# A conditioning MLP, the roots of three norms and the last two blocks' results, scheduled and routed differently in a two-layer mixture-of-experts kernel

## The chip, the cores and the metric

One core of a Trainium2 chip. The metric is the time of one execution in device microseconds; the kernel before took 790.74 us (median of three, 790.68 to 792.28).

## The reference

`x` is (32, 128, 128) in float32: 32 batches of 128 tokens with 128 features. Two layers are added to it, each a conditioning and a feed-forward part:

```
x = x + L0_ffn(L0_cond(x, cond_512))
x = x + L1_ffn(L1_cond(x, ids, cond_512, cond_64, fside))
```

`L0_cond` turns x into keys by a matrix whose rows are scaled per batch, attends within each token among 16 heads of 8 features, and projects back in the same way. `L0_ffn` routes each token over 16 experts by cosine logits, mixes the experts' q, k and v projections with the routing weights, attends over the tokens, and mixes 16 output projections. `L1_cond` is

```
h = ln(ln(x, pw_g[id], pw_b[id]), cp_g[id2], cp_b[id2]);  t, s = ln(x, table rows)
m, n, r = x + mlp_ln(each of three condition vectors)      # one row per batch
cat = [w0*h, w1*t, w2*m, w3*n, w4*r, w5*s];  out = ln(silu(cat @ int_W1 + b1) @ int_W2 + b2)
```

where `mlp_ln` is silu, a second linear layer and a layer norm. `L1_ffn` sends each token to the best two of 8 experts (gate and up of 256, silu, down) and adds both results, weighted.

## The kernel before, in words

The tokens are 8 blocks of 512. Every engine has its own instruction list, written out over a common step number `g`; engines meet only through semaphores (a `Signal` names the steps that an engine has done), so an engine may run ahead of the others until it waits. `due(g, X, f)` runs `f` for the block whose step X falls on g (a block every 16 steps), `cond_due(g, X, f)` does so for the second layer's blocks, which begin at the steps `COND_AT`, and `tile_at` for the tiles of 128 expert rows, one a step from step 150 on, 71 in all.

*First layer, steps 0 to 127.* Each step is one expert of one block: DVE makes z (the input times one routing weight, three steps ahead, L1201), ACT rounds it (`round_z`, L1798), POOL takes the remainder (`split_z`, L2041), and PE multiplies both with three projections (L672 to L679) and does three matmuls of an output projection (L731 to L733), which ACT weighs (`terms`, L1848) and DVE sums. Beside that, in half of the steps, POOL makes two products of the heads' attention a step (L2035) and DVE sums them (L1088).

*The conditioning MLP, steps 89 to 96 (`MLP` is 89).* The three MLPs of the condition vectors are small: PE's first layer (`cond_first`), ACT's Silu (`cond_hidden`, L1864), PE's second layer (`cond_second`, L747), DVE's normalisation (`cond_norm`, L1250 to L1268: three adds of the bias, statistics, aggregation, an inverse root by three Newton steps, three results, all in SBUF after the adds), PE's transposes (`cond_turned`, L754), ACT's copies, `cond_base` (L761) and `cond_bias` (L767). DVE also adds three weight slabs (`cond_sum`), copies six table pieces into the zeroed `tabT`, and at step 98 casts the tables (`cond_tables`, twenty instructions).

*Second layer.* Per block there are three norms (`STATS1`, `STATS2`, `STATS3`): DVE takes statistics (L1319, L1323), POOL makes the inverse root (`inverse_root`, L2061 to L2066), and ACT applies it one step later (`normalised_x`, `normalised_pn`, `normalised_out`, L1879 to L1893). POOL also writes each block's rows, sorted by expert, to DRAM by eight indirect DMAs (`sort`, L2106), and the weighted result of every tile (`spread_results`, L2123). Within a step POOL does split_z, attention products, gathers, the roots, the spread, then the sorts. The first tile's load waits for the sorts of block 3.

*Tiles and the end.* SP loads a tile's rows (`load_tile`, L2218) four steps ahead; PE transposes it (L599), multiplies gate and up (L915) with weights that DVE fetched (L1569), ACT and DVE make the hidden rows (L1953, L1579), PE multiplies down (L927), ACT weighs (L1959), POOL spreads. SP loads the results of blocks 0 to 5 (`load_parts`, 512 KB each, L2229) from step 210 on, between tile loads, once the first 55 tiles have landed; DVE adds them to `x1` (`add_result`, L1587, two adds a block) every second step from 214 on, and SP stores (L2235). Blocks 6 and 7 are loaded, added and stored once the last tile's spread has landed, the loads and stores on SP too.

Of the kernel before, what the change touches and what calls it, by code (L numbers as in the profile page):

```python
# [14 lines left out]
P = 128  # L15
# [145 lines left out]
ADD_A, ADD_B = LOAD_A + 4, TILES_AT + MTILES + 4  # L161
# [8 lines left out]
def build(nc, ins, out, ctx):  # L170
# [38 lines left out]
    p1 = whole("p1", [P, 1833])  # L209
# [51 lines left out]
    def scratch(name, shape, byte):  # L261
# [32 lines left out]
    mlp_b2 = [p1[0:NBATCH, 1416 + 128 * i:1544 + 128 * i] for i in range(3)]  # L294
    pcol = {n: p1[:, 1800 + i:1801 + i] for i, n in enumerate(
        ("int_b1", "int_g", "int_be", "b1_0", "b1_1", "b1_2", "g_0", "be_0", "g_1", "be_1", "g_2", "be_2"))}
    cp_bT, tm_bT, ms_bT = p1[:, 1812:1817], p1[:, 1817:1822], p1[:, 1822:1825]
# [8 lines left out]
    mlp_mv = at(H, 1, "mlp_mv", [NBATCH, 3, 2])  # L306
    mlp_var = at(H, 1, "mlp_var", [NBATCH, 4, 3])
# [71 lines left out]
                                                "pm64", "pm32", "p2")}  # L379
# [13 lines left out]
    parts_loaded = [semaphore(f"parts_loaded{k}") for k in range(GROUP)]  # L393
    out_written = semaphore("out_written")
# [42 lines left out]
    cond_dve = signal("cond_dve", *numbered(("o", 3), ("bn", 3), ("ag", 3), "eps", "seed",  # L437
                                            ("n", 9), ("z", 3), "wx0", "wx", "base", ("t", 6), "bias", ("hi", 4),
                                            ("tmp", 4), ("lo", 4), "b2zero", "b2hi", "b2tmp", "b2lo", "marks", "filled"))
    mixed_act, cond_act = signal("mixed_act", *numbered(("w", 6))), signal("cond_act", *numbered(("h", 3), ("T", 3)))  # L440
    tab_zeroed = signal("tab_zeroed", "tabT", "bias")
# [30 lines left out]
    x_added = signal("x_added", "first", "second")  # L472

# [121 lines left out]
    def _(e):  # L595
# [168 lines left out]
        def cond_bias():  # L764
            w.wait_ge(*cond_dve.at(0, "t5"))
# [49 lines left out]
        def mix_x(b):  # L815
            w.wait_ge(*cond_dve.at(0, "wx"))
# [115 lines left out]
        for g in range(FIRST, END):  # L932
# [52 lines left out]
    def _(e):  # L985
# [257 lines left out]
        def cond_sum():  # L1243
            w.wait_ge(*keys_pe.at(NBLK - 1, "keys"))
            w.wait_ge(*mixed_act.at(0, "w5"))
            e.tensor_tensor(Wx, W1[:, 2, :], W1[:, 3, :], ALU.add).then_inc(*cond_dve.up(0, "wx0"))
            w.wait_ge(*cond_dve.at(0, "wx0"))
            e.tensor_tensor(Wx, Wx, W1[:, 4, :], ALU.add).then_inc(*cond_dve.up(0, "wx"))

        def cond_norm():  # L1250
            s = cond_dve
            w.wait_ge(*cond_pe.at(0, "second"))
            for i in range(3):
                e.tensor_tensor(mlp_o[:, i, :], bank[6][0:NBATCH, 128 * i:128 * i + 128], mlp_b2[i],
                                ALU.add).then_inc(*s.up(0, f"o{i}"))
            w.wait_ge(*s.at(0, "o2"))
            for i in range(3):
                e.bn_stats(mlp_st[:, i, :], mlp_o[:, i, :]).then_inc(*s.up(0, f"bn{i}"))
# [4 lines left out]
            e.tensor_scalar(mlp_var[:, 0, :], mlp_mv[:, :, 1], 1e-5, None, ALU.add).then_inc(*s.up(0, "eps"))  # L1263
            w.wait_ge(*s.at(0, "eps"))
            rsqrt(s, 0, "n", mlp_var[:, 0, :], *(mlp_var[:, 1 + i, :] for i in range(2)))
            for i in range(3):
                e.tensor_scalar(mlp_o[:, i, :], mlp_o[:, i, :], mlp_mv[:, i, 0:1], mlp_var[:, 0, i:i + 1],
                                ALU.subtract, ALU.mult).then_inc(*s.up(0, f"z{i}"))  # L1268

        def cond_base():  # L1270
            s = cond_dve
            w.wait_ge(*cond_pe.at(0, "base"))
            e.tensor_scalar(base, bank[6][:, 0:NBATCH], pcol["int_b1"], None, ALU.add).then_inc(*s.up(0, "base"))
            w.wait_ge(*tab_zeroed.at(0, "tabT"))
            n = 0
            for k, (src, at_, width) in enumerate(((cp_bT, 0, 5), (tm_bT, 0, 5), (ms_bT, 5, 3))):
                for o in (0, LO):
# [1096 lines left out]
```

## Time and profile before

| | |
|---|---|
| median of three runs | 790.74 us (790.68 to 792.28) |
| the profiled execution | 787.59 us, its span 785.8 us |
| busy PE / DVE / POOL / ACT | 649.0 / 616.6 / 553.5 / 518.5 us |
| mean granted clock of PE | 0.967 |
| DMA | 100.65 MB, mean 128 GB/s |

The page's line of busy tenths, PE in 40 slices of 19.6 us:

```profile
PE   2132787999999999999789999997776888879982
```

Three parts can be told apart: a start with little for PE, the first layer with PE at nine tenths or more and a dent in its twentieth slice, and from the 27th on the second layer, where no engine is full until the tiles alone are left. PE's clock has two levels; a granted clock of 1.0 is the higher one.

### The profile page before, as it was taken

The numbers are of one execution on the slowest core, as the hardware profiler recorded it, in microseconds if no ns is written. First come the engines' busy times: TensorE is split into PE (matmuls) and PEld (weight loads), VectorE is DVE, ScalarE is ACT, GpSimd is POOL, SyncE is SP. The second block draws the span as 40 slices with busy tenths as digits, with TensorE's granted clock in tenths as the row PEclk, the third lists the DMA queues.
The fourth block names the chain that finished last, engine by engine and source line by source line (L and its number), as shares of the span: only waits on it lengthen the run. The fifth ranks groups of instructions, "written<-read, shape, count | busy, mean of one in ns | idle before, by whom it ended". The sixth has DMA issues, their size and how long they took to land.

```text
span 785.8 us, 12948 instructions
## 1 busy us (share of the span) xinstructions
PE 649.0 (83%) x3376; PEld 516.6 (66%) x3376; DVE 616.6 (78%) x1607; ACT 518.5 (66%) x1460; POOL 553.5 (70%) x561
## 2 busy tenths in 40 slices
PE   2132787999999999999789999997776888879982
PEld 1020564877877878878578767775554776869981
DVE  2998987889999999999978754664566857686774
ACT  4354444677888888887557778768677655545651
POOL 3887799798796996987945555576156277777772
PEclk9999999999999999999989999999889999999997
DMA  7601686758667758587368676306011231233366
GB/s 224 227 1 55 121 189 135 181 155 144 165 142 156 154 125 164 144 141 163 95 126 192 168 143 152 109 18 229 21 55 45 76 98 51 63 94 86 105 190 221
DMA packets 91784, 100.65 MB, mean 128 GB/s; under 512 B 8496, under 2 KB 67152, under 8 KB 91584
## 3 DMA queue, kind: packets, MB, share of 16 engines
q1 hardware_dynamic: 85856, 86.71, 46.7%
q0 software_dynamic: 5856, 13.12, 5.3%
q8 instruction: 28, 0.46, 0.2%
q14 instruction: 44, 0.36, 0.2%
HBM read 66.36 MB, written 33.44 MB: 127 GB/s over the span
## 4 chain that ended last, share of the span: by engine, by line
PE 41%; POOL 21%; DVE 15%; ACT 10%; issue 9%; DMA 3%; SPq 1%; DVEq 0%; POOLq 0%; ACTq 0%
POOL av_l L2035 10%; POOL zl_l L2041 5%; PE bank L672 5%; PE bank L673 5%; PE bank L679 5%; PE bank L915 5%; PE bank L599 3%; ACT terms L1848 3%; PE bank L927 2%; PE bank L731 2%; PE bank L733 2%; PE bank L732 2%; DVE sc_l L1047 2%; POOL sorted L2106 2%; DVE osum_l L1088 2%
## 5 line engine op out<-in xcount | busy, mean ns | idle before, releaser
L2041 POOL TENSOR_TENSOR zl_l<-z_l,zh_l 128x512 fp32r<-128x512 f32 x128 | 164.6, 1291 | 66.9 <-ACT zh_l L1798 66.5
L1848 ACT ACTIVATE terms<-bank,w_out_l 128x128 f32<-128x128 f32 x512 | 164.6, 505 | 44.4 <-PE bank L733 42.8
L2035 POOL TENSOR_TENSOR av_l<-sc_l,kd_l 128x512 f32<-128x512 f32 x126 | 151.4, 1223 | 18.8 <-ACT sc_l L1740 11.1
L672 PE MATMUL bank<-zh_l,wqkvhi_l 128*128 128x512 f32 x384 | 156.2, 407 | 7.3 <-ACT zh_l L1798 5.8
L673 PE MATMUL bank<-zh_l,wqkvlo_l 128*128 128x512 f32 x384 | 153.3, 399 | 0.0
L679 PE MATMUL bank<-zl_l,wqkvhi_l 128*128 128x512 f32 x384 | 115.1, 408 | 9.8 <-POOL zl_l L2041 9.6
L1798 ACT ACTIVATE zh_l<-z_l 128x512 fp32r<-128x512 f32 x128 | 85.1, 665 | 33.8 <-DVE z_l L1201 23.8
L1201 DVE TENSOR_TENSOR z_l<-bank,w_all_l 128x512 f32<-128x512 f32 x128 | 86.8, 679 | 13.9 <-POOL zl_l L2041 11.2
L679 PEld LDWEIGHTS bank<-zl_l,wqkvhi_l 128*128 128x128 f32 x384 | 70.8, 190 | 32.8 <-POOL zl_l L2041 16.9
L672 PEld LDWEIGHTS bank<-zh_l,wqkvhi_l 128*128 128x128 f32 x384 | 73.4, 191 | 27.5 <-issue 10.4
L1088 DVE TENSOR_REDUCE osum_l<-av_l 128x32 f32<-128x512 f32 x128 | 82.3, 676 | 9.6 <-POOL av_l L2035 9.4
L2123 POOL DMA_INDIRECT planes<-res_l,dest_l x71 | 70.6, 994 | 25.9 <-issue 15.9
L915 PE MATMUL bank<-xt_l,wg_l 128*128 128x128 f32 x568 | 78.7, 283 | 7.8 <-DVE wg_l L1569 7.0
L673 PEld LDWEIGHTS bank<-zh_l,wqkvlo_l 128*128 128x128 f32 x384 | 73.6, 192 | 15.9 <-issue 0.7
L915 PEld LDWEIGHTS bank<-xt_l,wg_l 128*128 128x128 f32 x568 | 71.5, 197 | 14.3 <-DVE wg_l L1569 10.9
L731 PE MATMUL bank<-wohi_l,oh_l 128*128 128x512 f32 x128 | 63.4, 495 | 6.6 <-ACT terms L1848 6.4
L1240 DVE TENSOR_REDUCE x<-terms 128x128 f32<-128x1152 f32 x32 | 43.1, 1346 | 20.0 <-ACT terms L1848 20.0
L1579 DVE TENSOR_TENSOR hT_l<-sg_l,bank 128x256 f32<-128x256 f32 x71 | 29.8, 419 | 35.7 <-ACT sg_l L1953 21.7
L1953 ACT ACTIVATE sg_l<-bank 128x256 f32<-128x256 f32 x71 | 27.4, 385 | 38.8 <-PE bank L915 38.0
L733 PE MATMUL bank<-wohi_l,ol_l 128*128 128x512 f32 x128 | 51.6, 403 | 0.0
L2061 POOL TENSOR_SCALAR rstd_l<-mean_var_l 128x4 f32<-128x4 f32 x24 | 7.1, 296 | 62.7 <-DVE mean_var_l L1323 61.9
L732 PE MATMUL bank<-wolo_l,oh_l 128*128 128x512 f32 x128 | 51.2, 400 | 0.0
(295 smaller groups left out, 1445.8 us busy)
## 6 DMA issues: line engine op xcount, KB each, us to landing
w_all_l<-w_rows SPq DMA_DIRECT2D x128, 256.0 KB, 3.9
sorted<-zero_row SPq DMA_DIRECT2D x30, 585.0 KB, 8.2
xs_l<-sorted SPq DMA_DIRECT2D x71, 65.0 KB, 2.1
pw_rows<-pw_row_l SPq DMA_DIRECT2D x32, 128.0 KB, 2.7
pw_l<-pw_rows SPq DMA_DIRECT2D x8, 512.0 KB
parts_l<-planes SPq DMA_DIRECT2D x8, 512.0 KB, 5.4
w_ff_l<-in_w_ff SPq DMA_DIRECT2D x8, 384.0 KB, 6.0
xT_l<-in_xT SPq DMA_DIRECT2D x8, 256.0 KB, 4.2
```

Of the source, the lines that this page charges most:

```text
L672: e.matmul(bank[i], wqkv[0][:, k, i, :], zh[n % RING], start=k == 0, stop=False)
L673: e.matmul(bank[i], wqkv[1][:, k, i, :], zh[n % RING], start=False, stop=False)
L679: ins_ = e.matmul(bank[i], wqkv[0][:, k, i, :], zl[n % RING], start=False, stop=k == E0 - 1)
L731: e.matmul(ob, hi, wo[0][:, es, :], start=True, stop=False)
L915: ins_ = e.matmul(bank[1 + t % 2][:, col(i)], wg[t % 2][:, col(i)], xt[t % 2], start=True, stop=True)
L1088: e.tensor_reduce(osum[:, j, HD * h0:HD * (h0 + QH)].rearrange("p (h d) -> p h d", d=HD), av[n % 4].rearrange("p (h d s) -> p h d s", s=HE ...
L1201: e.tensor_tensor(z[n % 3], bank[3], w_all[n % W_RING], ALU.mult).then_inc(*z_made.up(n, "z"))
L1798: e.activation(zh[n % RING], z[n % 3], ACT.Copy).then_inc(*z_rounded.up(n, "z"))
L1848: e.activation(terms[four // 2][:, :, n % 8], ob[:, col(i)], ACT.Copy, bias=0.0, scale=w_out[b % 2][:, j, n:n + 1]).then_inc(*out_act.up(b ...
L2035: e.tensor_tensor(dst, p, v, ALU.mult).then_inc(*av_made.up(av_count(b, n)[0], "av"))
L2041: e.tensor_tensor(zl[n % RING], z[n % 3], zh[n % RING].bitcast(F32), ALU.subtract).then_inc(*z_split.up(n, "z"))
L2123: e.indirect_dma_start(planes, bass.IndirectOffsetOnAxis(ap=dest[:, t:t + 1], axis=0), res[t % RES_RING], None).then_inc(res_written[t % R ...
```

## The change

Conditioning MLP: the second layer and all that follows it come one or two steps later; the bias is added in one instruction in PSUM, and each instruction of the Newton chain has at least one operand in PSUM; `cond_sum` moves to POOL as `sum_weights` at step 98; `tabT` is put together on the host and loaded; `cond_tables` yields after nearly each instruction and runs five a step. POOL: the three roots are made one step later, ahead of the attention products and of the step's spread. End: adds of blocks 0 to 5 come every third step from 215 on, their stores too (the last two behind SP's half loads), and blocks 6 and 7 are loaded and stored in two halves each, one from SP's queue, one from ACT's.

```diff
-ADD_A, ADD_B = LOAD_A + 4, TILES_AT + MTILES + 4
+ADD_A, ADD_B = LOAD_A + 5, TILES_AT + MTILES + 7
...
+    mlp_bank = bank[6][0:NBATCH, 0:384].rearrange("p (i o) -> p i o", i=3)
+    mlp_mv = bank[6][0:NBATCH, 384:390].rearrange("p (i k) -> p i k", i=3)
+    mlp_xp, mlp_yp, mlp_a = (bank[6][0:NBATCH, 392 + 4 * i:395 + 4 * i] for i in range(3))
...
@@ PE: mix_x, and the steps
-            w.wait_ge(*cond_dve.at(0, "wx"))
+            w.wait_ge(*prep_pool.at(0, "wx"))
-            if g == MLP + 1:
+            if g == MLP + 2:
                 cond_second()
-            if g == MLP + 3:
+            if g == MLP + 4:
                 cond_turned()
-            if g == MLP + 4:
+            if g == MLP + 6:
                 cond_base()
-            if g == MLP + 6:
+            if g == MLP + 8:
                 cond_bias()
...
@@ DVE: cond_norm
-            for i in range(3):
-                e.tensor_tensor(mlp_o[:, i, :], bank[6][0:NBATCH, 128 * i:128 * i + 128], mlp_b2[i],
-                                ALU.add).then_inc(*s.up(0, f"o{i}"))
+            e.tensor_tensor(bank[6][0:NBATCH, 0:384], bank[6][0:NBATCH, 0:384], mlp_b2, ALU.add).then_inc(*s.up(0, "o"))
...
-            e.tensor_scalar(mlp_var[:, 0, :], mlp_mv[:, :, 1], 1e-5, None, ALU.add).then_inc(*s.up(0, "eps"))
-            w.wait_ge(*s.at(0, "eps"))
-            rsqrt(s, 0, "n", mlp_var[:, 0, :], *(mlp_var[:, 1 + i, :] for i in range(2)))
+            e.tensor_copy(mlp_mean, mlp_mv[:, :, 0]).then_inc(*s.up(0, "mean"))
+            for k, to in enumerate((mlp_xp, mlp_x)):
+                e.tensor_scalar(to, mlp_mv[:, :, 1], 1e-5, None, ALU.add).then_inc(*s.up(0, f"eps{k}"))
...
+            for k in range(3):
+                e.scalar_tensor_tensor(out=mlp_a, in0=mlp_y, scalar=-0.5, in1=mlp_yp, op0=ALU.mult,
+                                       op1=ALU.mult).then_inc(*s.up(0, f"a{k}"))
...
+                e.tensor_tensor(mlp_b, mlp_a, mlp_x, ALU.mult).then_inc(*s.up(0, f"b{k}"))
...
@@ DVE: the late adds, and the steps
+        def add_late(b):
+            s = half_added
+            for i in range(2):
+                cs, js = slice(TILES * b + 2 * i, TILES * b + 2 * i + 2), slice(2 * i, 2 * i + 2)
+                w.wait_ge(*((half_loaded[b - EARLY_BLOCKS], 16) if i else (parts_loaded[b % GROUP], 32)))
+                for k, step in enumerate(("first", "second")):
+                    e.tensor_tensor(x1[:, cs, :], x1[:, cs, :], parts[b % GROUP][:, js, k, :], ALU.add).then_inc(
+                        *s.up(b - EARLY_BLOCKS, f"{step}{i}"))
...
-                if g == (ADD_A + 2 * b if b < EARLY_BLOCKS else ADD_B):
-                    finish(add_result(b))
+                if g == min(ADD_A + 3 * b if b < EARLY_BLOCKS else ADD_B, ADD_B):
+                    if b < EARLY_BLOCKS:
+                        finish(add_result(b))
+                    else:
+                        add_late(b)
@@ ACT: load_half and store_half as on SP, after its last step
+        for b in range(EARLY_BLOCKS, NBLK):
+            load_half(b, 1)
+        for b in range(EARLY_BLOCKS, NBLK):
+            store_half(b, 1)
@@ POOL
+            cond_due(g, STATS3 + 1, root_out)
+            cond_due(g, STATS1 + 1, root_x)
+            cond_due(g, STATS2 + 1, root_pn)
             for c in weights_due(g):
                 weight(c)
...
-            cond_due(g, STATS3, root_out)
-            cond_due(g, STATS1, root_x)
-            cond_due(g, STATS2, root_pn)
+            if g == MLP + 9:
+                sum_weights()
             t = tile_at(g, DOWN + 1)
             if t >= 0:
                 spread_results(t)
@@ SP
+        def load_half(b, i):
+            for k in range(RES_RING):
+                w.wait_ge(res_written[k], 16 * ((MTILES - 1 - k) // RES_RING + 1))
+            w.wait_ge(*x_added.at(b - GROUP, "second"))
+            first = PAD_ROWS + 2 * b * BLK
+            e.dma_start(parts[b % GROUP][:, 2 * i:2 * i + 2, :, :].rearrange("p t k d -> p (t k d)"),
+                        planes[first:first + 2 * BLK, :].rearrange("(p n) d -> p (n d)", p=P)[
+                            :, 4 * P * i:4 * P * (i + 1)]).then_inc(parts_loaded[b % GROUP], 16)
+        def store_half(b, i):
+            rows = slice(TILES * b + 2 * i, TILES * b + 2 * i + 2)
+            w.wait_ge(*half_added.at(b - EARLY_BLOCKS, f"second{i}"))
+            e.dma_start(out[rows, :, :].rearrange("b p d -> p b d"), x1[:, rows, :]).then_inc(out_written, 16)
...
+                e.dma_start(tabT, ins["tabT"]).then_inc(loaded["tabT"], 16)
...
-                if g == LOAD_A + 2 * b + 6:
+                if g == LOAD_A + 3 * b + 8:
                     store(b)
         for b in range(EARLY_BLOCKS, NBLK):
-            load_parts(b)
+            load_half(b, 0)
+        for b in range(EARLY_BLOCKS):
+            if LOAD_A + 3 * b + 8 >= END:
+                store(b)
         for b in range(EARLY_BLOCKS, NBLK):
-            store(b)
-        e.wait_ge(out_written, 16 * NBLK)
+            store_half(b, 0)
+        e.wait_ge(out_written, 16 * (NBLK + NBLK - EARLY_BLOCKS))
```

## Rows read from the trace of the kernel before

**Rows 1.** Busy us by stretch: PE, PEld, DVE, ACT, POOL; clock, DMA share, GB/s.
```profile
380.00:400.00 20.00, 13.33 (x49) 9.58 (x47) 19.40 (x39) 9.41 (x28) 14.86 (x13) 0.83 0.33 84
...
440.00:460.00 20.00, 20.00 (x91) 15.72 (x90) 14.87 (x33) 15.26 (x42) 9.79 (x13) 1.00 0.82 170
```

**Rows 2.** Timeline of PE around the MLP: start, us, instruction, idle before and its releaser.
```profile
383.46 0.84 PE L747 MATMUL bank<-p,mlp_h_l 128*32 128x128 f32 x6 [2.61 <-ACT mlp_h_l L1864]
...
393.92 0.52 PE L754 MATMUL bank<-const,mlp_o_l 32*128 32x32 f32 x3 [3.82 <-DVE mlp_o_l L1267]
...
400.71 0.83 PE L761 MATMUL bank<-mlp_T_l,p 128*128 128x32 f32 x6 [0.95 <-ACT mlp_T_l L1870]
```

**Rows 3.** Chain of waits, 370 to 445 us: start, us, what.
```profile
371.21 0.23 PE bank L673
...
395.17 0.43 PE bank L673
```

**Rows 4.** Timeline of DVE, the MLP's normalisation.
```profile
385.66 0.61 DVE L1254 TENSOR_TENSOR mlp_o_l<-bank,p 32x128 f32<-32x128 f32 x3
...
387.34 3.79 DVE L1263 TENSOR_SCALAR mlp_var_l<-mlp_mv_l 32x3 f32<-32x3 f32 x1
...
393.02 0.84 DVE L1267 TENSOR_SCALAR mlp_o_l<-mlp_o_l,mlp_mv_l,mlp_var_l 32x128 f32<-32x128 f32 x3
```

**Rows 5.** Timeline of POOL at the MLP and at roots and sorts.
```profile
389.86 1.25 POOL L2041 TENSOR_TENSOR zl_l<-z_l,zh_l 128x512 fp32r<-128x512 f32 x1
...
590.32 0.24 POOL L2061 TENSOR_SCALAR rstd_l<-mean_var_l 128x4 f32<-128x4 f32 x1 [6.15 <-DVE mean_var_l L1323]
...
603.74 0.96 POOL L2106 DMA_INDIRECT sorted<-yx,pos_l  x1 [0.31 <-issue]
...
625.12 0.90 POOL L2061 TENSOR_SCALAR rstd_l<-mean_var_l 128x4 f32<-128x4 f32 x1 [1.80 <-DVE mean_var_l L1323]
```

**Rows 6.** Timeline of DVE, first and last of the router's 15 Newton instructions.
```profile
424.56 0.16 DVE L1096 TENSOR_SCALAR bank<-bank 128x4 f32<-128x4 f32 x1
...
426.75 0.16 DVE L1112 SCALAR_TENSOR_TENSOR rv_l<-rv_l,bank 128x4 f32<-128x4 f32 x1
```

**Rows 7.** Page, costliest groups: form and count, busy, mean ns, idle before.
```profile
L1201 DVE TENSOR_TENSOR z_l<-bank,w_all_l 128x512 f32<-128x512 f32 x128 | 86.8, 679 | 13.9 <-POOL zl_l L2041 11.2
...
L1088 DVE TENSOR_REDUCE osum_l<-av_l 128x32 f32<-128x512 f32 x128 | 82.3, 676 | 9.6 <-POOL av_l L2035 9.4
```

**Rows 8.** Timeline of DVE and ACT ahead of the first tile.
```profile
586.62 0.16 DVE L1417 TENSOR_SCALAR yx<-r_l 128x4 f32<-128x4 f32 x1
...
606.64 1.65 ACT L1885 ACTIVATE pn_l<-pn_l,rstd_l 128x128 f32<-128x128 f32 x4 [0.16 <-POOL rstd_l L2066]
...
609.71 0.28 ACT L1947 ACTIVATE xt_l<-bank 128x128 f32<-128x128 f32 x1 [0.28 <-PE bank L599]
```

**Rows 9.** Waits, 735 to 786 us: total, times, longest.
```profile
PE bank L599 <- DMA xs_l<-sorted: 1.6, 3, 0.7
...
PE bank L915 <- DVE wg_l L1569: 1.3, 2, 0.9
...
PE bank L927 <- DVE hT_l L1579: 0.7, 1, 0.7
```

**Rows 10.** Chain of waits at the end: last spread and first load of parts.
```profile
773.55 2.78 DMA planes<-res_l,dest_l
...
776.72 3.50 DMA parts_l<-planes
```

**Rows 11.** Timeline at the end.
```profile
771.00 2.86 DVE L1587 TENSOR_TENSOR x<-x,parts_l 128x512 f32<-128x512 f32 x4
...
771.76 1.48 POOL L2123 DMA_INDIRECT planes<-res_l,dest_l  x1 [0.30 <-issue]
...
771.97 0.37 ACT L1959 ACTIVATE res_l<-bank,xs_l 128x128 f32<-128x128 f32 x1 [1.08 <-PE bank L927]
```

**Rows 12.** Waits, 600 to 707 us.
```profile
ACT h_l L1893 <- POOL rstd_l L2066: 9.0, 4, 3.6
```

More of the change, by code:

```diff
@@ L208, in build @@
     aw = whole("aw", [P, 6])
-    p1 = whole("p1", [P, 1833])
+    p1 = whole("p1", [P, 1812])
     tabs_raw = whole("tabs_raw", [P, 3, P])
@@ L393, in build @@
     parts_loaded = [semaphore(f"parts_loaded{k}") for k in range(GROUP)]
+    half_loaded = [semaphore(f"half_loaded{b}") for b in range(EARLY_BLOCKS, NBLK)]
     out_written = semaphore("out_written")
@@ L764, in cond_bias @@
         def cond_bias():
-            w.wait_ge(*cond_dve.at(0, "t5"))
+            w.wait_ge(loaded["tabT"], 16)
+            w.wait_ge(*cond_dve.at(0, "base"))
             for k, i in enumerate((0, 1, 5)):
@@ L1274, in cond_base @@
[L1274 to L1277, printed above, removed]
-                    e.tensor_copy(tabT[:, k, o + at_:o + at_ + width], src).then_inc(*s.up(0, f"t{n}"))
-                    n += 1
+            e.tensor_scalar(base, bank[6][:, 0:NBATCH], pcol["int_b1"], None, ALU.add).then_inc(*cond_dve.up(0, "base"))
         def cond_bias():
             w.wait_ge(*cond_pe.at(0, "bias"))
-            w.wait_ge(*tab_zeroed.at(0, "bias"))
+            w.wait_ge(*prep_pool.at(0, "bias"))
@@ L1629, in _ @@
             finish(route)
-            if g == MLP + 2:
+            if g == MLP + 3:
                 cond_norm()
-            if g == MLP + 3:
-                cond_sum()
-            if g == MLP + 5:
+            if g == MLP + 7:
                 cond_base()
-            if g == MLP + 7:
+            if g == MLP + 9:
                 cond_bias()
             if g == TABLES:
-                cond_tables()
+                tables = cond_tables()
+            step(tables, 5)
             norm_3, norm_2, norm_1 = cond_due(g, STATS3, norm_out), cond_due(g, STATS2, norm_pn), cond_due(
@@ L1996, in _ @@
                 cond_hidden()
-            if g == MLP + 4:
+            if g == MLP + 5:
                 cond_copied()
@@ L2049, in scale_values, with bias_zeroed, sum_weights @@
                 *vals_pool.up(b, "scaled"))
-        def tables_zeroed():
+        def bias_zeroed():
             w.wait_ge(*keys_pe.at(NBLK - 1, "keys"))
-            e.memset(tabT, 0.0).then_inc(*tab_zeroed.up(0, "tabT"))
-            e.memset(bias_raw, 0.0).then_inc(*tab_zeroed.up(0, "bias"))
+            e.memset(bias_raw, 0.0).then_inc(*prep_pool.up(0, "bias"))
+        def sum_weights():
+            w.wait_ge(*mixed_act.at(0, "w5"))
+            e.tensor_tensor(Wx, W1[:, 2, :], W1[:, 3, :], ALU.add).then_inc(*prep_pool.up(0, "wx0"))
+            w.wait_ge(*prep_pool.at(0, "wx0"))
+            e.tensor_tensor(Wx, Wx, W1[:, 4, :], ALU.add).then_inc(*prep_pool.up(0, "wx"))
         def inverse_root(b, made, s, pre, sets):
@@ L2219, in load_tile, with load_half @@
                 xs_loaded[t % XS_RING], 16)
+        def load_half(b, i):
+            for k in range(RES_RING):
+                w.wait_ge(res_written[k], 16 * ((MTILES - 1 - k) // RES_RING + 1))
+            w.wait_ge(*x_added.at(b - GROUP, "second"))
+            first = PAD_ROWS + 2 * b * BLK
+            e.dma_start(parts[b % GROUP][:, 2 * i:2 * i + 2, :, :].rearrange("p t k d -> p (t k d)"),
+                        planes[first:first + 2 * BLK, :].rearrange("(p n) d -> p (n d)", p=P)[
+                            :, 4 * P * i:4 * P * (i + 1)]).then_inc(parts_loaded[b % GROUP], 16)
         def load_parts(b):
@@ L2230, in load_parts, with store_half @@
                 "(p n) d -> p (n d)", p=P)).then_inc(parts_loaded[b % GROUP], 16)
+        def store_half(b, i):
+            rows = slice(TILES * b + 2 * i, TILES * b + 2 * i + 2)
+            w.wait_ge(*half_added.at(b - EARLY_BLOCKS, f"second{i}"))
+            e.dma_start(out[rows, :, :].rearrange("b p d -> p b d"), x1[:, rows, :]).then_inc(out_written, 16)
         def store(b):
@@ L2336, in layout @@
     ins["tabs"], ins["ids"] = tabs, ids
+    tabT = np.zeros((P, 3, LO + 8), np.float32)
+    for o in (0, LO):
+        for i, (name, at_) in enumerate((("cp_b", 0), ("tm_b", 0), ("ms_b", 5))):
+            rows_ = f[pre + name]
+            tabT[:, i, o + at_:o + at_ + len(rows_)] = rows_.T
+    ins["tabT"] = tabT
     place = 2 * np.arange(NTOK).reshape(NBLK, P, TILES).transpose(1, 0, 2).reshape(P, -1)
```

64 lines of the change are left out of this document (42 added, 22 removed).

## The prediction, made before the changed kernel ran

> **What bounds the kernel now.** I read the page first, then the busy time by stretches, then the timeline of each engine where PE is not full, and last the chain of waits at the end. PE sets the pace through most of the span: between 440 and 460 us it is busy for all 20.00 us, but between 380 and 400 only 13.33 of 20, and there its granted clock is 0.83 [rows 1]. A second place where it waits is the last tiles, for their rows and for DVE [rows 9]. So there are two places to gain, each with its own limit: the small conditioning MLP around 380 to 401 us, and the end. Between them, from 560 to 707 us, POOL's order is the limit in places.
>
> The MLP stretch: PE stops three times, 2.61 us ahead of the second layer (L747), 3.82 us ahead of the transposes (L754) and 0.95 us ahead of L761 [rows 2]: 7.4 us. After the second stop its matmuls come every 0.43 us where they came every 0.23 before [rows 3], that is at the lower of its two clock levels, for one step of twelve 512-column matmuls: 12 x 0.20 = 2.4 us. Together 9.8 us. The long stop ends with DVE's normalisation, and in that the reader should see one instruction: L1263, three numbers per partition, lasts 3.79 us and ends at 391.13 [rows 4], where POOL's subtraction ends at 391.11 [rows 5]. It stood behind POOL's work, with nothing but SBUF operands. The same kind of chain with one PSUM operand in each instruction (the router's Newton steps, 15 instructions) ran from 424.56 to 426.91, 2.35 us, each about 0.16 [rows 6].
>
> **The change part by part.**
> *Normalisation and its steps.* The second layer moves one step later, so the table load and the Silu ahead of it lie beside a whole PE step: the 2.61 goes. The normalisation moves a step with it. PE would then be at L754 at 390.1 (393.92 less its wait of 3.82) - 2.6 + one more step of 2.8 (12 x 0.23) = 390.3. DVE was at the normalisation at 385.66 [rows 4]; now it first does that step's z and its two reductions, 0.68 + 2 x 0.68 by the page's means [rows 7], so it begins at 387.7. Its new cost: add, statistics and aggregation 1.68 as now (385.66 to 387.34; from PSUM, one add for three), the Newton chain 2.35 plus 0.1 for the copied mean, and 0.84 for the three results [rows 4, 6]: 5.0, against 8.2 now. It ends at 392.7, so PE still waits 2.4. The 0.95 at L761 goes, since that step now has two PE steps ahead of it. Whether the clock falls on a 2.4 wait: it did not after the 2.61 one (PE's next steps ran at 0.23), it did after 3.82; I take that it holds. Gain 9.8 - 2.4 = 7.4. Bounds: 5.0 if the clock falls all the same, 9.8 if DVE arrives in time.
>
> *Work taken off DVE.* The two sums of weights go to POOL, the six copies into tabT become one load on SP's queue (60 KB, behind which the spread weights are queued; SP otherwise waits for z), and the table casts come five a step instead of twenty at once. I count these at nothing: DVE is three z ahead of PE, and PE was full at 440 to 460 whatever DVE did. If that cover were gone, the sums alone would cost POOL two instructions at a quarter of its 1.25 us ones [rows 5], and the rest can only help DVE. Bounds -1 to +1.
>
> *Inverse roots one step later on POOL, ahead of that step's spread.* In the present order POOL stands at a root until DVE's statistics are there, with sorts and spreads of the same step queued behind it: 6.15 us at 590.32 and 1.80 us at 625.12 [rows 5]. Now these go first. At 590.32 two sorts of block 3, whose last input DVE writes at 586.8 [rows 8], fit in the wait; one is 0.96 + 0.31 [rows 5], so the last of the eight, at 603.74 now, comes 2.5 us earlier, and with it the first tile. But ACT is almost on the path: it copies the first tile at 609.71 after waiting only 0.28, and only PE's part, the transposes behind the normalisation that ended at 608.29 [rows 8] and stand behind the tile's in PE's list, moves by about 1.2 (from 609.5). I take 1.2; bounds 0.3 and 2.5. Later roots come after one spread and one sort more, 2.5 us, but POOL is then also one such pair ahead, so they fall at the same time. What stays is that POOL ends this stage one pair ahead. While PE projects (400 to 527), splitting z no longer stands behind a root; PE has little idle there: 0.5, bounds 0 and 1.
>
> *The end.* The first part loads wait for the spread of tile 54, and the last tile loads are queued behind them on SP; with POOL 2.5 us ahead both come earlier, and PE's three waits for tiles, 1.6 us [rows 9], go. Of the adds (1.43 a block [rows 11]) four ran between the last tiles, now two (every third step instead of every second). Those four made PE wait 1.3 + 0.7 = 2.0 [rows 9]; add 0 was hidden by a late tile and no longer is, so I let the two cost 1.0 each. Loop: 3.6 - 2.0 = 1.6. The last result is ready at 772.34, but its spread starts at 773.55, because the one before it lasted 1.48 [rows 10, 11]; with POOL ahead 0.5 of that 1.2 stays: 0.7. From the landing at 776.33 to the end are 9.45 us: a load of 3.50, four adds of 2.86 together, a store [rows 10, 11]. In halves the last store is 128 KB, not 256, and the first add can start on half a block; against it stand eight adds instead of four, twenty semaphore waits on ACT too, and stores 4 and 5, which SP now issues after its half loads. I take 0.5; bounds -1 (those stores delay the halves) and +1.5 (half of the load and the store's smaller part). Sum of the end 2.8; bounds -1.2 (below) and 5.
> The trace before has no load that ACT issues. By the Trainium skill (DMA: Bandwidth & Descriptors, Issuing engines are not separate DMA queues) transfers from SP and ACT run on the same DMA engines and interleave, so two queues give no bandwidth; by it the 0.5 would be 0 and the sum 11.4. No row here shows it.
>
> Sum: 7.4 + 1.2 + 0.5 + 2.8 = 11.9. The profiled execution took 787.59 (span 785.8 and 1.8 around it); it is 3.15 under the median of the three timed ones, 790.74, and I take the same difference there: 778.8.
>
> **The rivals.**
> 1. *DVE becomes the bound in the MLP stretch, or the clock falls again.* For it: DVE is busy 19.40 of 20 there [rows 1]. Then only what leaves DVE counts, 8.2 - 5.0 = 3.2 and the two sums of about 2, so 5.2 instead of 7.4: 781.0. Against it: 3.65 of those 19.40 is the blocked L1263, and the reductions end two steps later.
> 2. *Adds hold back the last spreads.* Adds 2 to 5 now stand in one block of eight instructions behind the last tile, 8 x 0.715 = 5.7 us. If POOL can't issue beside them, the last spread waits for their end, some 4.0 us later than I put it: end 2.8 - 4.0 = -1.2, in all 7.9, 782.8. For it: the spread beside the four adds at 771.00 took 1.48 where others take 0.96 [rows 5, 11]. Against it: it was lengthened by 0.5 and not held until the adds ended at 773.86. The Trainium skill (SBUF — State Buffer, SBUF: two separate sides) has the rule behind this: POOL can't write DMA descriptors while DVE holds the port pair that they share; the 1.48 agrees with a part of it only.
> 3. *The roots come too late (slower).* If POOL, at each of the six roots from 625 to 680, has no spare pair, each comes one spread and one sort later, 2.5 us, and ACT's normalisation with it; ACT already waits 9.0 us for the output's four [rows 12]. Price 6 x 2.5 = 15.1, and what POOL's lead brought (1.2, and the loop's 1.6) is gone; 7.4 + 0.5 + 0.7 + 0.5 = 9.1 stay: 6.0 slower, 796.7. It decides once four roots are late. Against it: at 625.12 it does wait, 1.80 [rows 5], so the pair finds its place before the first of them, and from there the counts between roots are as before.
> 4. *The change doesn't do what it says at the end:* the tail is bound by DMA, which the halves and the order leave as it is. Then 9.1 remain: 781.6.
>
> **How the numbers follow.** Forecast 0.50 at 778.8, its own range 776 to 781.5; rival 1 0.16, rival 2 0.12, rival 4 0.14, rival 3 0.08. The range takes in rivals 1, 2 and 4 and, where rivals 1 and 4 meet with the roots at their lower bound, 5.0 + 0.3 = 5.3, 785.5; below, the MLP, the projection and the end at their upper bounds give 9.8 + 1.2 + 1 + 5 = 17, 773.8, rounded to 773.5. A difference under 0.2% (1.6 us) can't be told from none here. Faster holds in all cases but rival 3, which I split 0.06 slower and 0.02 within, and add 0.02 for meetings of cases: faster 0.90, within 0.04, slower 0.06.
>
> **What would show it.** In the profile after: PE's wait for the MLP's transposes near 2.4 and no stretch of 0.43 matmuls behind it; the normalisation near 5.0 with no instruction over 0.6; the waits ahead of L747 and L761 gone; the eight sorts of block 3 ending some 2.5 earlier relative to the root of block 5; ACT's waits for the roots from 600 to 707 no longer than now; one wait of PE for a tile at most in the last six; the last spread about 0.5 behind the last result; from its landing to the end about 9. The prediction is wrong if the MLP stretch gives under 5, if ACT's waits for roots grow by more than 3 in all, or if the last spreads stand until the adds end.

## The result, and the profile after

The changed kernel took 782.74 us (median of four runs, 780.59 to 783.24), the kernel before, on the same chip, 791.13 (790.68 to 792.28): a ratio of 0.9887, 95% interval 0.9865 to 0.9908, so 8.4 us faster where 11.9 were forecast (778.8). The profiled execution of after took 782.84 us, its span is 781.0; the profiled execution of before took 787.59, span 785.8. Medians and ratios here and below leave out executions more than 1.5% above the fastest of their kernel; only mlp_once has any, two of twelve.

The span is only 4.8 us shorter, and the gain did not come where the forecast put it. The table shows how far the same instructions of the two traces stand apart, in us from the timelines (of DVE, but for the scores, which are PE's); negative means ahead of before. hT are the hidden rows of a tile; tiles count from 0.

| event, time before | after | what lies ahead of it |
|---|---|---|
| z at 372.8 | -0.6 | first layer, which the change doesn't touch |
| PE's scores of block 5, 420.7 | -6.9 | the MLP |
| reduction of the outputs at 434.5 | -1.5 | table casts, block 5's attention |
| the same at 514.5 | -1.2 | projection |
| the same at 598.3 | -0.6 | roots, first sorts |
| first tile's hT, 614.7 | -3.1 | block 3's sorts |
| hT of tile 60, 751.3 | -4.4 | tiles |
| last hT, 770.7 | -5.8 | last tiles, adds |
| end of the span, 785.8 | -4.8 | last spread, last two blocks |

So the MLP brought 6.3 us by the scores of block 5 (6.9 less the 0.6 that were there before it), and 5.4 of them were gone by 434.5. PE's scores, before and after:

```profile
420.71 1.14 PE L696 MATMUL bank<-qT_l,qT_l 128*128 128x128 f32 x8
```
```profile
413.80 1.14 PE L701 MATMUL bank<-qT_l,qT_l 128*128 128x128 f32 x8
```

The view of after by stretches shows where the lead went (first column the stretch, then PE busy, PEld, DVE, ACT, POOL, granted clock, DMA share, GB/s; it answers to [rows 1]):

```profile
380.00:400.00 20.00, 17.74 (x78) 13.80 (x77) 18.75 (x46) 12.97 (x39) 17.32 (x15) 0.91 0.48 124
400.00:420.00 20.00, 20.00 (x102) 15.93 (x102) 11.01 (x23) 14.57 (x43) 10.69 (x11) 1.00 0.69 175
420.00:440.00 20.00, 15.78 (x73) 12.71 (x72) 19.07 (x75) 13.12 (x39) 9.42 (x11) 0.91 0.64 149
```

Between 380 and 400 PE is busy 17.74 us (13.33 before), but between 420 and 440, where before's PE was busy for 19.65, it is now busy for 15.78, with DVE at 19.07 and the clock at 0.91. PE's waits of after from 380 to 440 us are two (total, times, longest):

```profile
PE bank L604 <- DVE ol_l L1233: 4.2, 1, 4.2
PE bank L759 <- DVE mlp_o_l L1282: 2.3, 1, 2.3
```

Before had three at the MLP [rows 2] and one of 0.3 for ol_l. The timeline of PE shows the matmuls behind each wait:

```profile
391.84 0.38 PE L759 MATMUL bank<-const,mlp_o_l 32*128 32x32 f32 x3 [2.26 <-DVE mlp_o_l L1282]
392.16 0.79 PE L677 MATMUL bank<-zh_l,wqkvhi_l 128*128 128x512 f32 x1
392.75 0.63 PE L678 MATMUL bank<-zh_l,wqkvlo_l 128*128 128x512 f32 x1
...
436.27 0.95 PE L604 MATMUL bank<-const,xn_l 128*128 128x128 f32 x4 [4.22 <-DVE ol_l L1233]
...
437.45 0.63 PE L678 MATMUL bank<-zh_l,wqkvlo_l 128*128 128x512 f32 x1
```

Behind either wait a 512-column matmul is shown with 0.63 us, and one comes every 0.43 us, for some 3 us (elsewhere they are 0.40 and 0.23): that is the lower of the two clock levels. And the timeline of DVE shows why ol_l, the remainder of block 5's attention output, was late:

```profile
386.79 0.54 DVE L1252 TENSOR_TENSOR bank<-bank,p 32x384 f32<-32x384 f32 x1
...
390.75 1.04 DVE L1282 TENSOR_SCALAR mlp_o_l<-bank,mlp_s_l 32x128 f32<-32x128 f32 x3
...
414.97 0.69 DVE L1213 TENSOR_REDUCE sm_l<-bank 128x4 f32<-128x512 f32 x1 [3.81 <-PE bank L701]
...
417.04 0.35 DVE L1304 CAST tabs_tmp<-tabs_raw 128x128 fp32r<-128x128 f32 x2
...
417.57 1.59 DVE L1308 TENSOR_TENSOR tabs_hl_l<-tabs_raw,tabs_tmp 8x128 fp32r<-8x128 f32 x2
...
422.18 1.22 DVE L1308 TENSOR_TENSOR tabs_hl_l<-tabs_raw,tabs_tmp 8x128 fp32r<-8x128 f32 x1
...
435.46 0.67 DVE L1233 TENSOR_TENSOR ol_l<-bank,oh_l 128x512 fp32r<-128x512 f32 x1
```

The normalisation is what was forecast: 386.79 to 391.79, 5.0 us, with no long instruction in it (before: [rows 4]). Later DVE stands idle for 3.81 us ahead of L1213, the maximum over block 5's scores; from there to ol_l it doesn't stop for 20.5 us. In that stretch lie the table casts, five a step. The subtractions among them (L1308) are held up twice: 1.59 us for two and 1.22 for one, where the same form takes 0.23 in casts_once below; both times POOL was splitting z (from 417.52 and 421.96). Before, all twenty stood ahead of the scores' maximum, and from there to ol_l were 16.7 us:

```profile
421.89 0.69 DVE L1207 TENSOR_REDUCE sm_l<-bank 128x4 f32<-128x512 f32 x1 [0.18 <-PE bank L696]
...
438.57 0.67 DVE L1227 TENSOR_TENSOR ol_l<-bank,oh_l 128x512 fp32r<-128x512 f32 x1
```

The rest of the trace, against the rows of before. The roots: POOL now puts two sorts of block 3 ahead of the root. It waits 4.70 us for their input and then 0.42 for the root, where it waited 6.15 for the root alone [rows 5]; the last of the eight sorts starts at 600.66, before at 603.74.

```profile
587.15 0.96 POOL L2159 DMA_INDIRECT sorted<-yx,pos_l  x1 [4.70 <-DVE yx L1435]
588.41 0.96 POOL L2159 DMA_INDIRECT sorted<-yx,pos_l  x1 [0.30 <-issue]
589.79 0.24 POOL L2114 TENSOR_SCALAR rstd_l<-mean_var_l 128x4 f32<-128x4 f32 x1 [0.42 <-DVE mean_var_l L1341]
...
600.66 0.96 POOL L2159 DMA_INDIRECT sorted<-yx,pos_l  x1 [0.30 <-issue]
```

PE's transpose of the first tile, before and after:

```profile
609.34 0.33 PE L599 MATMUL bank<-const,xs_l 128*128 128x128 f32 x1 [2.80 <-DMA xs_l<-sorted]
```
```profile
606.21 0.33 PE L604 MATMUL bank<-const,xs_l 128*128 128x128 f32 x1 [0.28 <-DMA xs_l<-sorted]
```

ACT's waits for the output's roots are the same 9.0 us [rows 12]. The end, from the timelines of ACT (last result), POOL (last two spreads), DVE (adds) and SP's queue (loads and stores); it answers to [rows 10, 11]:

```profile
766.28 0.37 ACT L1989 ACTIVATE res_l<-bank,xs_l 128x128 f32<-128x128 f32 x1 [1.00 <-PE bank L933]
766.04 1.43 POOL L2176 DMA_INDIRECT planes<-res_l,dest_l  x1 [0.57 <-issue]
767.77 1.15 POOL L2176 DMA_INDIRECT planes<-res_l,dest_l  x1 [0.30 <-issue]
765.22 5.77 DVE L1615 TENSOR_TENSOR x<-x,parts_l 128x512 f32<-128x512 f32 x8
773.76 0.88 DVE L1607 TENSOR_TENSOR x<-x,parts_l 128x256 f32<-128x256 f32 x2 [2.77 <-DMA parts_l<-planes]
776.04 2.72 DVE L1607 TENSOR_TENSOR x<-x,parts_l 128x256 f32<-128x256 f32 x6 [1.41 <-DMA parts_l<-planes]
770.93 0.81 SPq L2281 DMA_DIRECT2D parts_l<-planes  x2
771.79 0.98 SPq L2304 DMA_DIRECT2D out<-x  x2
```

From the start of the last spread to the end of the span are 13.23 us (12.25 before): DVE waits once more, 1.41 us, for the second half of block 6, while SP's stores of blocks 4 and 5 run beside the four half loads.

### The profile page after: what moved, and what is told of

Same layout as the page of the kernel before. It is cut to its first block, busy times and chain, and to the rows that moved or that the text cites. A ratio compares the mean times of both kernels' runs of the same rounds, so it can differ in the third digit from the quotient of the medians.

```text
span 781.0 us, 12966 instructions
## 1 busy us (share of the span) xinstructions
PE 643.2 (82%) x3376; PEld 512.4 (66%) x3376; DVE 616.0 (79%) x1606; ACT 519.0 (66%) x1460; POOL 553.0 (71%) x562
## 4 chain that ended last, share of the span: by engine, by line
PE 41%; POOL 20%; DVE 18%; ACT 10%; issue 9%; DMA 2%; DVEq 0%; POOLq 0%; SPq 0%; ACTq 0%
POOL av_l L2083 10%; PE bank L921 5%; POOL zl_l L2089 5%; PE bank L677 5%; PE bank L678 5%; PE bank L684 5%; PE bank L604 3%; DVE sc_l L1053 2%; PE bank L933 2%; ACT terms L1878 2%; PE bank L736 2%; PE bank L738 2%; PE bank L737 2%; DVE osum_l L1094 2%; DVE prod_l L1047 1%
## 5 line engine op out<-in xcount | busy, mean ns | idle before, releaser
L684 PE MATMUL bank<-zl_l,wqkvhi_l 128*128 128x512 f32 x384 | 113.7, 404 | 11.9 <-POOL zl_l L2089 11.8
L921 PE MATMUL bank<-xt_l,wg_l 128*128 128x128 f32 x568 | 77.0, 279 | 10.0 <-DVE wg_l L1587 9.7
L921 PEld LDWEIGHTS bank<-xt_l,wg_l 128*128 128x128 f32 x568 | 69.7, 193 | 16.6 <-DVE wg_l L1587 13.2
L1047 DVE TENSOR_TENSOR prod_l<-bank,kk_l 128x1152 f32<-128x1152 f32 x32 | 43.3, 1354 | 8.1 <-ACT kd_l L1739 7.5
```

Source lines behind the costliest of these rows:

```text
L684: ins_ = e.matmul(bank[i], wqkv[0][:, k, i, :], zl[n % RING], start=False, stop=k == E0 - 1)
L921: ins_ = e.matmul(bank[1 + t % 2][:, col(i)], wg[t % 2][:, col(i)], xt[t % 2], start=True, stop=True)
```

## The experiments

Theory S says that the whole MLP gain arrived and was given back by the spread table casts. Its rivals are that DVE is full there in any order, or that POOL's new order costs it. Beside that, each part of the change was run alone. Times are medians; the ratio is to the kernel before, on the same chip, so kernels of different chips are compared by their ratios.

| kernel | us | ratio, 95% interval |
|---|---|---|
| MLP's part alone (mlp_only) | 790.69 | 1.0006 (0.9980 to 1.0033) |
| MLP's part, casts in one go (mlp_once) | 783.23 | 0.9914 (0.9883 to 0.9946) |
| roots alone (roots_only) | 781.86 | 0.9898 (0.9861 to 0.9935) |
| end alone (end_only) | 790.09 | 0.9988 (0.9966 to 1.0010) |
| after, casts in one go (casts_once) | 776.15 | 0.9808 (0.9772 to 0.9844) |
| casts_once with before's end (no_end) | 774.17 | 0.9810 (0.9775 to 0.9845) |
| casts_once, halves from SP alone (halves_sp) | 775.65 | 0.9822 (0.9790 to 0.9854) |
| casts_once, two stores later (stores_behind) | 776.43 | 0.9825 (0.9787 to 0.9862) |
| casts_once, other order of adds (arrival) | 774.50 | 0.9814 (0.9781 to 0.9848) |
| casts_once, norm in SBUF (norm_sbuf) | 781.19 | 0.9905 (0.9873 to 0.9936) |
| casts_once, whole blocks at the end (late_adds) | 776.60 | 0.9846 (0.9814 to 0.9879) |
| late_adds, transposes a step later (turn_later) | 775.48 | 0.9836 (0.9803 to 0.9870) |

**The MLP's part alone.** Before, with the MLP's steps, norm, tabT, sums and casts of the change; roots and end as they were.

> The conditioning MLP's part alone (steps moved, normalisation in PSUM, tabT by DMA, sums of weights on POOL, table casts five a step); roots and end as before. Theory S (the spread casts give the gain back): the trace of after is 7.3 us ahead of before at z number 100, and 1.5 us ahead at z number 110, behind a PE wait of 4.2 us for block 5's ol_l; the five casts a step stand between block 5's scores (DVE 414.97) and its ol_l (435.46). By S this kernel shows the same: 7 us ahead by z 100, a PE wait near 4 for ol_l of block 5 and a lower granted clock behind it, and a time 0.5 to 2 us under before. Rival W (the give-back comes from the roots, since POOL's new order delays the split of z): then the MLP part alone keeps its gain, 6 to 8 us under before, and no wait near 4 for ol_l.

It is no faster than before. Its lead is 6.2 us at block 5's scores, as in after, and 0.9 at 434.5; at 514.5 it is 1.6 us behind. The wait took another form than in after: the long one is for zl_l, the remainder of z that POOL makes.

```profile
PE bank L682 <- POOL zl_l L2056: 4.3, 1, 4.3
PE bank L602 <- DVE ol_l L1231: 0.7, 1, 0.7
```
```profile
433.21 0.24 POOL L2081 TENSOR_SCALAR rstd_l<-mean_var_l 128x4 f32<-128x4 f32 x1 [8.13 <-DVE mean_var_l L1339]
```

POOL in its old order stood 8.13 us at a root, whose statistics DVE had late, with the splits of z queued behind it. So the lateness on DVE is there, as S says, but which engine hands it on to PE depends on the order of the roots; S had put the wait at ol_l, and a time of 0.5 to 2 us under before.

**The casts in one go.** The change with one line of it undone; the same line in the MLP's part alone.

```
-            step(tables, 5)
+            finish(tables)
```

> The whole change, but the twenty table instructions in one go at their old place (step 98) and not five a step. Theory S: they then fill the 3.8 us in which DVE waits for block 5's scores, ol_l of block 5 comes some 4 us earlier, PE's wait for it is under 1 us, the clock holds, and the time is 4 to 6 us under after's (about 777.5). Rival D (DVE is full in that stretch whatever the order): the same work ends at the same time, PE waits 4 us there or for the late z, and the time is within 1 us of after's 782.7.

> The MLP's part alone, as in mlp_only, but with the table instructions in one go; roots and end as before. Theory S (the spread casts gave the gain back): no PE wait over 1 us for block 5's ol_l nor 4.3 us for POOL's zl_l (mlp_only had that one); 4 to 6 us under before, 785 to 787. Rival (the MLP's gain can be kept only with the roots one step later, since POOL's splits of z stand behind them): the 4.3 us wait for zl_l stays and the time is within 2 us of before.

Both keep the lead. In casts_once DVE's stretch from the scores' maximum to ol_l is 15.1 us, with nothing of the tables in it:

```profile
416.87 0.69 DVE L1213 TENSOR_REDUCE sm_l<-bank 128x4 f32<-128x512 f32 x1
431.99 0.67 DVE L1233 TENSOR_TENSOR ol_l<-bank,oh_l 128x512 fp32r<-128x512 f32 x1
```

and PE is full, at the full clock:

```profile
420.00:440.00 20.00, 20.00 (x103) 16.36 (x102) 18.59 (x71) 17.59 (x53) 11.93 (x13) 1.00 0.83 177
```

It is 6.6 us faster than after by the medians, 6.2 by the ratios (0.9887 less 0.9808, of 790), a little more than the 4 to 6 expected. DVE is about as busy between 420 and 440 us, 18.59 of 20 against 19.07, so it isn't the amount but the place: the rival falls. mlp_once, with the old roots, is 5.4 under before by the medians and 6.8 by the ratio; PE's wait for ol_l is 0.4 and the one for zl_l is gone. casts_once keeps the gain with POOL's new order and mlp_only lost it with the old one, so the rival on POOL falls too. The times of mlp_once spread from 774.85 to 787.84, so the size of its gain is known less well than its sign.

**The roots alone.** Before, with POOL's three calls (`cond_due(g, STATS3 + 1, root_out)` and two more) ahead of the step's weights, sorts and spreads.

> The inverse roots one step later on POOL alone. Theory L (POOL's lead): block 3's sorts come 2.5 us earlier, the first tile with them, and the last tile loads wait less; by the traces 1.5 to 2.5 us at the first tile and about 1.3 at 700 us: 2 to 4 us under before. Rival (late roots): ACT's waits for roots grow, and the kernel is no faster or slower, by up to 6 us.

It is 9.1 us faster by the medians, 8.1 by the ratio: more than twice the upper end of what was expected, and as much as the whole change (0.9898 against 0.9887). In its profiled execution it is 1.1 us ahead of before at 514.5, 2.2 at 598.3, 4.8 at the first tile and 6.3 at tile 60; its span is 779.4, 6.4 shorter. What is left of the 8 to 9 us would be in executions unlike the one that the profile of before shows. PE's waits from 695 us on for rows of a tile are 1.6 in that profile [rows 9], but in the profiled executions of end_only and of mlp_only, both with the old roots, there is one of 3.9:

```profile
PE bank L601 <- DMA xs_l<-sorted: 3.9, 1, 3.9
```

mlp_once, the third with the old roots, has none in its profile. In all ten executions with the new roots these waits are 0 to 0.5. SP's first load of parts stood, with the loads of tiles behind it, at 752.15 in before, at 754.13 in end_only, at 747.07 in mlp_once and at 744.78 here. The reading is that POOL's spreads, one every 1.26 us, are behind PE all the way, so that a lead which POOL gains at the first sorts (spread 12: 7.5 us earlier here) lasts to the end. That this wait makes up what is left is argued, not shown.

**The end alone.** Before, with the adds' steps, late adds, half loads and half stores of the change.

> The end alone: adds every third step, blocks 2 to 5 of them behind the last tile, the last two blocks in halves from two queues. Theory T (the halves don't pay): in the trace of after the time from the last spread's landing to the end is 10.4 us (before 9.45), since the stores of blocks 4 and 5 run beside the half loads and the second half of block 6 lands 1.41 us after DVE has finished the first; the loop gains about 0.8 from fewer adds between tiles; net within 1 us of before. Rival (the recorded forecast's term): loop 0.5 to 1.6 and tail 0.5 to 1.2 faster, 1.5 to 2.8 under before.

It is 0.9 us faster by the medians, and the interval takes in no change: theory T. From the start of the last spread to the end it takes 13.26 us, before 12.25, and the wait behind DVE's first add is 1.48.

**What in the end costs.** Four versions of casts_once: before's end; SP issuing all halves; SP waiting for the first add of block 6 before it stores blocks 4 and 5 (`w.wait_ge(*half_added.at(0, "first0"))`); and the adds over both blocks' first halves, then both second halves.

> The MLP's part with the table instructions in one go and the roots one step later; the end as before the change (whole loads on SP's queue, adds every second step). Theory T (the halves don't pay): from the start of the last spread to the end of the span 12.2 to 12.5 us (12.25 before, 12.45 with the roots alone) against 12.8 to 13.2 with halves; the loop about 1 longer for the adds between the last tiles: within 1.5 us of casts_once's 776.2. Rival (the forecast's term for the end): 2.0 to 2.8 slower than casts_once, 778.5.

> As casts_once, but SP issues all four half loads and all four half stores, ACT none. Theory Q (two queues bring no bandwidth; what limits the tail is the bytes): the last half lands at the same time after the last spread, the tail (start of the last spread to the end) is 12.6 to 13.2 us, 12.8 in casts_once. Rival (the second queue lets transfers start and flow beside each other): without it the tail is 0.8 to 2 us longer.

> As casts_once, but SP waits for the first add of block 6 before it issues the stores of blocks 4 and 5, which otherwise run beside the half loads. Theory B (those 512 KB delay the halves): DVE's wait for the second half of block 6, 0.93 us in casts_once and 1.41 in after, goes, and the tail falls from 12.8 to about 11.8. Rival (the halves are late for another reason, their own 1 MB or ACT's issue): the wait stays over 0.7 and the tail is 12.5 to 13.5, longer if the two stores are now the last to land.

> As casts_once, but DVE adds the halves that SP loads for both blocks first, and then the two that ACT loads. Theory O (SP's second half lands before ACT's first): DVE has no wait of over 0.3 behind its first add, and the tail falls by the 0.9 us of that wait, to about 11.9. Rival (the halves from both queues land together, the queues share the engines evenly): the wait only moves, and the tail stays within 0.3 of 12.8.

Their times can't be told apart (no_end is 2.0 us under casts_once by the medians, on another chip, and level with it by the ratio); their traces can. In the table, in us, the loop runs from the hT of tile 60 to the last hT, the tail from there to the end of the span:

| kernel | loop | tail |
|---|---|---|
| before | 19.40 | 15.14 |
| after | 17.97 | 16.12 |
| casts_once | 17.55 | 15.65 |
| no_end | 19.21 | 14.18 |
| halves_sp | 17.88 | 15.59 |
| stores_behind | 17.37 | 14.99 |
| arrival | 17.61 | 16.41 |
| late_adds | 17.66 | 15.87 |

Fewer adds between the last tiles give 1.4 to 1.7; the tail takes 1.0 (after against before) to 1.5 (casts_once against no_end) of it back. Two queues bring nothing: the tail is 15.59 with one, 15.65 with two. The Trainium skill (DMA: Bandwidth & Descriptors, Issuing engines are not separate DMA queues) says just that: the transfers meet on the same engines, and the second sequencer saves only its own issue; the two numbers agree. Theory O fell: with the other order DVE's second wait is 1.71 us, where it is 0.93 in casts_once, so SP's second half doesn't come ahead of ACT's. Its rival missed too, as the tail grew by 0.8. Theory B held in the trace of stores_behind, where the second wait is 0.29:

```profile
771.44 2.72 DVE L1607 TENSOR_TENSOR x<-x,parts_l 128x256 f32<-128x256 f32 x6 [0.29 <-DMA parts_l<-planes]
```

and the time from the start of the last spread to the end is 12.10 us, where about 11.8 was expected and casts_once has 12.77.

**Whole blocks behind late adds.** casts_once with `load_parts`, `add_result` and `store` of before for blocks 6 and 7, the adds' steps as in the change.

> As casts_once, but the last two blocks are loaded, added and stored whole from SP's queue, as before the change; the adds stay at every third step with blocks 2 to 5 behind the last tile. Theory H (in the end part the loop gains and the halves lose): from the 60th hT to the last 17.4 to 18 us as in casts_once (17.54; 19.2 with adds between the tiles), and from the last hT to the end 14.2 to 15.3 as with whole loads (casts_once 15.65): 0.5 to 1.4 under casts_once and no_end. Rival (the tail is long because the eight adds stand behind the last tile, not for the halves): the last stretch stays 15.5 to 16.4.

H fell, its rival held: the tail is 15.87, as long as with halves. Its loads have the same company (SP's four stores, of blocks 4 to 7, stand in one row behind them):

```profile
764.27 0.81 SPq L2286 DMA_DIRECT2D parts_l<-planes  x2
765.13 6.71 SPq L2297 DMA_DIRECT2D out<-x  x4
```

So halving neither gains nor costs. What lengthens the tail is that blocks 2 to 5 are added late. Of the 1.5 us between casts_once and no_end, the stores of blocks 4 and 5 beside the last loads are 0.7 (15.65 against 14.99); another 0.5 is that POOL's last spread but one, beside the adds, lasts 1.43 us, in no_end 0.96; 0.3 is open.

**The normalisation's operands.** casts_once with the small tiles of the norm in SBUF instead of bank 6, the instructions the same.

> As casts_once, but the small tiles of the MLP's normalisation (statistics' means, x, y, a) all lie in SBUF, same instructions in the same places. Theory P (an instruction on three numbers with SBUF operands alone can be blocked behind POOL's work, as L1263 was for 3.79 us; with one PSUM operand it isn't): one or more of the chain's instructions last over 1 us, PE's wait for mlp_o_l grows from 2.2 to 4 to 6 us, and the time is 2 to 4 us over casts_once's 776.2. Rival (the step moved later is what counts): the chain ends within 0.5 us of casts_once's, PE's wait stays 2.2.

Theory P held, and more strongly than expected: PE's wait is 7.7 us, and the kernel is 5.0 over casts_once by the medians and 7.7 by the ratios (0.9905 less 0.9808, of 790; the two ran on different chips). Over late_adds, which ran on the same chip as it and otherwise differs by the end part only, it is 4.6. One instruction holds the chain up, the copy of three means; the second fence is POOL in the same stretch.

```profile
388.38 5.57 DVE L1261 COPY mlp_s_l<-mlp_mv_l 32x3 f32<-32x3 f32 x1
```
```profile
386.75 2.40 POOL L2084 TENSOR_TENSOR av_l<-sc_l,kd_l 128x512 f32<-128x512 f32 x2
389.11 1.26 POOL L2090 TENSOR_TENSOR zl_l<-z_l,zh_l 128x512 fp32r<-128x512 f32 x1
390.35 2.36 POOL L2084 TENSOR_TENSOR av_l<-sc_l,kd_l 128x512 f32<-128x512 f32 x2
392.68 1.25 POOL L2090 TENSOR_TENSOR zl_l<-z_l,zh_l 128x512 fp32r<-128x512 f32 x1
```

The copy ends at 393.95, POOL's last row at 393.93: a copy of 32 x 3 numbers stood through all of POOL's work, until POOL had nothing to do. From bank 6, in PSUM, the same copy took 0.15 in after, beside the same work of POOL.

**The transposes a step later.** late_adds with `cond_turned` at `MLP + 5`, the copies at 6, base and bias together at 7.

> As late_adds, with the MLP's transposes one step later still (and base and bias of the step after in one), so that DVE's normalisation has a whole PE step more. Expected: PE's wait of 2.2 us for mlp_o_l goes, and the stretch at the lower clock behind it: 2 to 4 us under late_adds, near 772. Rival: the wait moves to the copies ACT makes of the transposed outputs (0.9 to 1.4), or DVE and not PE sets the pace from there on, and the gain is under 1 us.

The wait for mlp_o_l is gone, but another of the same size stands a few steps behind it, with the 0.43 us matmuls after it, and 0.8 us by the ratios is under what can be measured; 2 to 4 were expected:

```profile
PE bank L677 <- ACT qT_l L1831: 2.2, 1, 2.2
```

## Why the forecast came out as it did

The time fell into the range, 3.9 us over the forecast. That it came so near is luck: two of the terms were wrong by 5 us and more, in opposite directions.

*The MLP: the step right, what follows it not.* Forecast: a normalisation of 5.0, a wait of 2.4, a gain of 7.4. Measured: 5.0, 2.3, and 6.3 on PE at the scores. The clock takes the missing 1.1: "I take that it holds" was wrong, for behind the 2.26 us wait the matmuls from 392.2 to 395.3 came every 0.43, though they hadn't behind before's 2.61. What it cost can be read from arrival, which has the same wait (2.24) and the same matmuls behind it but kept its clock: from L759 to L766 are 5.96 us there and 7.49 in after, 1.5 more.

*Work taken off DVE: the step that failed.* It was counted at nothing, bounds -1 to +1, because "PE was full at 440 to 460 whatever DVE did". Those 20 us were read from a trace in which PE came to block 5's scores 7 us later. In after it is there earlier, and even without the casts DVE's list from the scores to ol_l takes 15.1 us (casts_once). The casts, moved from ahead of that list into it, made it 20.5, 5.4 longer; 2.1 of these are the held-up subtractions. It cost 5.4 in the trace and 6.2 to 6.6 in the times. Spreading work over steps was read as relief; it took the work out of a place where DVE waited for PE anyway (3.81 us of idle time ahead of L1213) and put it where DVE had none. The other two pieces, the sums on POOL and tabT by one load, were not run alone; mlp_once holds both and keeps its gain. Rival 1 named the right engine and, in part, the clock, but neither the stretch nor the cause.

*Roots: right in kind, far too small.* Forecast 1.2 at the first tile (bounds to 2.5) and 0.5 while PE projects; alone the part is worth 8 to 9 us. The two sorts did fit into the wait and the last came some 3 us earlier; but the first tile gained 2.5 (from -0.6 to -3.1), as PE's own wait for its rows, 2.80 us in before, went to 0.28. The step took ACT's 0.28 us of waiting as the limit and stopped there; PE, whose idle time it didn't read at that point, had ten times as much. In the projection the part is worth 1.1 in roots_only by 514.5, and it cut POOL's stop of 8.13 us in mlp_only to 5.34 in after. Rival 3 (roots too late) fell: ACT waits as before.

*The end.* Loop: forecast 1.6, measured 1.4. Last spread: forecast 0.7, measured nothing; from the last hT to the last spread are 2.89 us before and after, since the spread ahead of it lasts 1.43 beside the adds, before 1.48. Tail: forecast +0.5 with a bound of -1 "those stores delay the halves"; measured -1.0, of which those stores are 0.7 by stores_behind. Rival 2 fell: the last spreads issued at 766.04 and 767.77 while the adds ran on to 770.99. The Trainium skill (SBUF — State Buffer, SBUF: two separate sides) has POOL locked out of writing DMA descriptors while DVE runs an instruction in a two-port mode. Beside these adds the spreads went on, the first of them 0.5 us longer.

*From the profile to the time.* The forecast carried the 3.15 us by which the profiled execution of before lay under its median over to after. After has none (782.84 and 782.74). The profile of before came from one of its shorter executions, with 1.6 us of waits for tiles where two others with the old roots had 3.9; in the 23 runs of the kernel before in the first experiment the time went from 786.20 to 794.09. What is in such an offset can be removed by a change like any other wait. So the median moved 8.4 while the spans moved 4.8.

The first tile's place lies 6.8 us ahead of before in the profiled execution of halves_sp, 9.0 in casts_once and 12.2 in arrival, which share all code up to the end part. Two differences make up all but 0.9 us of that. At the z of 372.8, in the first layer, halves_sp is 1.8 behind before, casts_once 0.2 and arrival 1.3 ahead. And from L759 to L766, behind the wait for mlp_o_l, are 7.52, 8.92 and 5.96 us, by how long the clock stayed down. Not settled: why the clock differs, and why tiles 28 to 36 gain another 1.4 us in after and roots_only and lose 1.5 in casts_once.

## What to carry to other kernels

When a change brings one engine forward, count the other engines' lists again from the new moment: an engine that had "cover" in the old trace has less of it by just the amount gained. Work that fills an engine's wait is free where it stands; look for the wait ahead of it before spreading it out. And time each part alone: here one was worth 8 to 9 us, two were worth nothing as built, and one line undone gave another 6: casts_once, at 0.981 of before, beats both kernels, and no_end does the same without the new end.

## What the runs showed of the hardware that was not expected

- A DVE copy of 32 x 3 numbers between SBUF tiles took 5.57 us beside POOL's tensor operations, 0.15 us when its source was in PSUM. The Trainium skill (SBUF — State Buffer, SBUF: two separate sides) describes an exclusive lock that the loser waits for until the other's instruction ends; here it stood through five POOL instructions in a row (388.38 to 393.95), which is longer than one instruction's hold.
- The length of PE's wait does not tell whether the clock falls. In before it held behind 2.61 us (L747). Ahead of the MLP's transposes nine executions have a wait of 2.24 to 2.26: in arrival the clock held, and from there to L766 (or its like) are 5.96 us; in seven it fell for some 3 us, and they take 7.4 to 7.5; in casts_once, with the same instructions, it stayed down longest, and they are 8.92. The granted clock is the third column from the end, arrival first:

```profile
390.00:400.00 10.00, 8.85 (x43) 7.03 (x44) 8.91 (x16) 6.30 (x17) 7.00 (x7) 1.00 0.28 84
```
```profile
390.00:400.00 10.00, 7.75 (x23) 6.13 (x23) 9.16 (x20) 3.71 (x12) 7.25 (x7) 0.66 0.40 90
```
